# Encoders of a recommender tower: normalised pairs and tile sums given to other items

### What does this kernel compute?

```python
def _ln(x, g, b):
    m = x.mean(-1, keepdims=True)
    v = ((x - m) ** 2).mean(-1, keepdims=True)
    return (x - m) / jnp.sqrt(v + 1e-05) * g + b

def enc(W1, b1, g, be, W2, b2):
    h = jax.nn.gelu(_ln(x @ W1.T + b1, g, be), approximate=False)
    return (h @ W2.T + b2).reshape(Bsz, N, D)
sr = enc(er_W1, er_b1, er_g1, er_be1, er_W2, er_b2)
si = enc(ei_W1, ei_b1, ei_g1, ei_be1, ei_W2, ei_b2)
```

### What was edited?

The last four normalised pairs of the first half (numbers 4 to 7) go from items 1, 3, 4, 5 of M2 of the second layer to items 6, 7 of M3 of the first layer and items 1, 3 of M2. Of the second half's sums, number 3 goes from item 3 to item 2 of M2, and number 5 from item 4 to item 5. Nothing is computed otherwise. Both encoders use the tables.

```diff
         STATS_AT = [{(0, M7, 3): (0,), (0, M7, 4): (1,), (0, M7, 5): (2,), (0, M7, 7): (3,), (0, M6, 0): (4,), (0, M6, 2): (5,),
                      (0, M6, 4): (6,), (0, M6, 6): (7,)},
-                    {(0, M3, 7): (0,), (1, M2, 0): (1,), (1, M2, 1): (2,), (1, M2, 3): (3,), (1, M2, 4): (4, 5), (1, M2, 6): (6, 7)}]
+                    {(0, M3, 7): (0,), (1, M2, 0): (1,), (1, M2, 1): (2,), (1, M2, 2): (3,), (1, M2, 4): (4,), (1, M2, 5): (5,),
+                     (1, M2, 6): (6, 7)}]
...
         NORMS_AT = [{(0, M3, 2): 0, (0, M3, 3): 1, (0, M3, 4): 2, (0, M3, 5): 3,
-                     (1, M2, 1): 4, (1, M2, 3): 5, (1, M2, 4): 6, (1, M2, 5): 7},
+                     (0, M3, 6): 4, (0, M3, 7): 5, (1, M2, 1): 6, (1, M2, 3): 7},
                     {(1, M4, 2): 0, (1, M4, 3): 1, (1, M4, 4): 2, (1, M4, 5): 3,
                      (1, M5, 2): 4, (1, M5, 3): 5, (1, M5, 4): 6, (1, M5, 5): 7}]
```

### What does the profiler show before the change?

The page is one execution under the profiler, slowest core; times in us unless marked ns, Lnnn a source line. Parts: engine busy times, 40 slices in busy tenths (PEclk is TensorE's granted clock), DMA queues, the critical chain, the costliest instruction groups (busy, mean ns, idle before and its releaser), DMA issues. The chain is left out here.

```text
span 2937.7 us, 36288 instructions
## 1 busy us (share of the span) xinstructions
PE 2702.4 (92%) x13688; PEld 2203.8 (75%) x13688; DVE 1718.7 (59%) x2235; ACT 1166.7 (40%) x1697; POOL 292.9 (10%) x261
## 2 busy tenths in 40 slices
PE   7999899999999899979999998599978998969788
PEld 6888688888888688858888887477766777757666
DVE  5478765754497767542223222577644999987254
ACT  3434464234344553222111111355445656553354
POOL 1220212111210212000000000000004000013000
PEclk9999999999999999989999999799998999988899
DMA  8884759796965689553333233988834111132421
GB/s 294 201 229 165 179 156 253 258 284 161 232 211 145 154 221 245 193 189 153 123 129 129 120 123 131 204 223 210 200 113 155 53 50 57 50 116 99 161 104 40
DMA packets 199070, 478.49 MB, mean 163 GB/s; under 512 B 20082, under 2 KB 87666, under 8 KB 185908
## 3 DMA queue, kind: packets, MB, share of 16 engines
q1 hardware_dynamic: 170336, 359.27, 37.7%
q0 software_dynamic: 22576, 77.94, 14.2%
q10 hardware_dynamic: 6052, 39.85, 3.4%
HBM read 355.37 MB, written 90.18 MB: 152 GB/s over the span
## 5 line engine op out<-in xcount | busy, mean ns | idle before, releaser
L51 PE MATMUL enc_acc<-enc_b_hi,enc_w_hi 128*128 128x512 f32 x1792 | 702.7, 392 | 40.7 <-DVE enc_block L592 24.7
L52 PE MATMUL enc_acc<-enc_b_lo,enc_w_hi 128*128 128x512 f32 x1792 | 699.6, 390 | 0.0
L53 PE MATMUL enc_acc<-enc_b_hi,enc_w_lo 128*128 128x512 f32 x1792 | 699.6, 390 | 0.0
L574 DVE TENSOR_TENSOR enc_w_lo<-enc_w_raw,enc_w_hi 128x1024 fp32r<-128x1024 f32 x224 | 295.6, 1320 | 390.7 <-ACT enc_w_hi L454 390.6
L454 ACT ACTIVATE enc_w_hi<-enc_w_raw 128x1024 fp32r<-128x1024 f32 x224 | 236.7, 1058 | 603.7 <-PE enc_acc L53 481.9
L51 PEld LDWEIGHTS enc_acc<-enc_b_hi,enc_w_hi 128*128 128x128 f32 x1792 | 338.1, 189 | 114.0 <-issue 38.1
L52 PEld LDWEIGHTS enc_acc<-enc_b_lo,enc_w_hi 128*128 128x128 f32 x1792 | 338.1, 189 | 71.1 <-issue 1.0
L53 PEld LDWEIGHTS enc_acc<-enc_b_hi,enc_w_lo 128*128 128x128 f32 x1792 | 337.7, 188 | 70.5
L51 PE MATMUL proj_acc<-proj_s_hi,proj_w_hi 128*128 128x512 f32 x512 | 200.3, 391 | 20.3 <-DVE proj_s_lo L826 20.1
L849 DVE TENSOR_SCALAR proj_stage_d<-proj_acc,proj_b_col 128x512 f32<-128x512 f32 x64 | 43.6, 744 | 289.0 <-PE proj_acc L53 289.0
L52 PE MATMUL proj_acc<-proj_s_lo,proj_w_hi 128*128 128x512 f32 x512 | 200.0, 391 | 0.0
(11 more groups left out here) (195 smaller groups left out, 4541.3 us busy)
## 6 DMA issues: line engine op xcount, KB each, us to landing
enc_w_raw<-in_w_enc SPq DMA_DIRECT2D x296, 512.0 KB, 4.9
enc_w_raw<-in_w_enc POOLq DMA_DIRECT2D x88, 512.0 KB, 7.7
qkv<-proj_stage_d SPq DMA_DIRECT2D x32, 1024.0 KB, 3.9
enc_block<-enc_block POOLq DMA_DIRECT2D x60, 512.0 KB, 12.4
proj_s_raw<-s SPq DMA_DIRECT2D x18, 1024.0 KB, 7.9
sup_a_lo<-attn SPq DMA_DIRECT2D x68, 256.0 KB, 3.2
s<-enc_block SPq DMA_DIRECT2D x64, 256.0 KB, 5.9
qkv<-proj_stage_a ACTq DMA_DIRECT2D x16, 1024.0 KB, 3.9
```

The costliest lines, as they stand in the source:

```text
L51: nc.tensor.matmul(out, ah, bh, start=first, stop=False)
L52: nc.tensor.matmul(out, ah, bl, start=False, stop=False)
L53: return nc.tensor.matmul(out, al, bh, start=False, stop=last)
L574: nc.vector.tensor_tensor(w_lo[:, n % WS], in_slot(raw_index(g, p, i)), w_hi[:, n % WS].bitcast(F32), ALU.subtract).then_inc(w_lo_done, 1)
```

### How long did it take before?

| | |
|---|---|
| time, median of three runs (lowest to highest) | 2937.42 us (2933.4 to 2938.31) |
| the profiled execution: its own time, its span | 2939.51 us, 2937.7 us |
| TensorE busy | 2702.4 us (92%) |
| VectorE busy | 1718.7 us (59%) |
| ScalarE busy | 1166.7 us (40%) |
| idle of the encoders' matmuls at L51, most of it ended by | 40.7 us, 24.7 us by VectorE's eviction (L592) |
| encoders' second operand split on VectorE (L580), one | 1292 ns |

### What did the forecast say?

TensorE was taken to bound the encoders, with VectorE ending the wait at two places; waits of 8 us in place of 12.3 and less clock fall gave about 5 us back each, 10 in all: 2927 us, range 2916 to 2938.

### Did it help?

About level: a run takes 0.29% more time than it did.

| | before | after |
|---|---|---|
| median (lowest to highest), 9 runs each | 2937.42 us (2933.4 to 2941.86) | 2945.47 us (2942.34 to 2950.34) |
| ratio after / before, 95% interval | | 1.0029 [1.0018, 1.0039] |
| the profiled execution: its own time, its span | 2939.51 us, 2937.7 us | 2950.34 us, 2948.6 us |

The kernel is 8 us slower, 0.29%. The profiled execution after the change is the highest of its nine, so the two traces lie 10.9 us apart. The lines behind L210 have moved down by one: L575 is L574 of before, L593 is L592, L634 and L636 are L633 and L635, L425, L407, L411 and L394 are L424, L406, L410 and L393.

What follows compares the result with a forecast made beforehand.

Steps and rivals of the forecast that it cites:

- The shortening: Fifth item of M2, both encoders: without the pair and with one sum, the wait shrinks; about 5 us back at each place.
- 6 us there in place of 12.3: Last eviction in the fifth item of M2: 4 us plus 2 us from GpSimd's additions, where 12.3 us were lost.
- 2 us at the start of M2: Start of the second half's first product: a new TensorE wait of about 2 us, as fuller items use up VectorE's lead.
- 4 + 2 us at the last eviction: Fifth item of M2: 4 us for the same last eviction, plus 2 us from GpSimd's additions.
- the squares would no longer stand behind a gelu: Fifth item of M2: after the change it has one sum and no pair, its squares not behind a gelu; no separate size.
- The first of the two full items: Last items of the product before M2: the first receiving a pair takes about 8.6 us on VectorE against 5.4.
- 2 us for GpSimd's work: Last eviction in the fifth item of M2: GpSimd's additions add 2 us to the wait.
- the forecast's reason: Fifth item of M2: VectorE's pair and two sums precede the eviction TensorE needs; fewer ahead shorten the wait, about 10 us in all.
- The way to the other side: Both encoders: earlier pairs empty the lead, two waits of 7 to 8 us replace one, 2946 us; chance of slower 0.06.
- the lead: VectorE's lead over TensorE before M2; items of about 8.6 us against 5.4 use it up.

### Why was the prediction wrong?

**What held.** The forecast said that VectorE ended TensorE's wait in the fifth item of M2, that this wait cost about 12 us in each encoder, and that one pair and one sum fewer in this item would shorten it. The place and the price before the change were right: TensorE's starts lay 11.2 us apart there, at 351.69 and 362.87 us, and the clock fell behind the wait. The shortening did not come as forecast. In the first encoder the starts lay 11.2 us apart again after the change, at 357.30 and 368.49 us; in the second TensorE stood 6.8 and 1.7 us where it had stood 11.6 us, about 2.3 us less with the clock. The forecast had 6 us there in place of 12.3.

**The step that failed: the sizes of the two waits after the change, 2 us at the start of M2 and 4 + 2 us at the last eviction.** The forecast said that the squares would no longer stand behind a gelu. That holds for the fifth item of M2, but in the last item of M3 the moved pair put a gelu ahead of a square; and the sum had no term for the DMA sums that this square releases. Two costs were missing.

First, the wait at the start of M2 was 5.7 and 6.6 us of matmuls (26 and 30 at 0.22 us) and not 2. The first of the two full items was sized well: 8.6 us forecast, 8.55 us measured between two weight splits of VectorE. The next took 9.25 us, as ScalarE made a copy and a square of the other half, 0.95 us each from start to start, between the gelu and the next weights. TensorE stood 3.55 us, and then ran eight matmuls 0.43 us apart and not 0.23. With the copy and the square put ahead of the gelu, and nothing else, the wait was 1.63 us and the clock stayed at 1.00: 2.2 us of matmuls were lost in the first encoder.

Second, the pair in the last item of M3 held back that square, and with it the first of three sums that go one after another by DMA. The first went out at 330.02 us and not at 319.01; VectorE, now free of the pair, stood idle for 6.78 us until the third had landed. The room that the moved pair left was taken by this wait. Behind the same chain GpSimd's four subtractions came in one piece of 10.29 us, since all their pairs were ready, and stood beside VectorE: a sum took 3.58 us there, and in the second encoder a weight split 11.37 us, against 1.22 us alone. The forecast had 2 us for GpSimd's work.

The Trainium skill, SBUF — State Buffer, section "SBUF: two separate sides", says that VectorE with two SBUF inputs and GpSimd take a shared pair of ports for a whole instruction, whichever starts first, and the other is blocked. The 11.37 us beside 9.93 us of subtractions agree that the other is blocked, but here it was for a piece of four instructions, and VectorE's record began first (989.39 us, GpSimd's 989.74 us; GpSimd's times are rough). The same section says that compute does not slow a DMA, except one issued by GpSimd, as these sums are, while a two-port operation of VectorE keeps GpSimd from writing the descriptors. The third sum landed 9.4 us after its issue beside the subtractions, and 10.1 us when they were held back, which agrees that they did not slow it; no row here shows the exception.

**The main cause of the measured time is the new wait at the start of M2, opened by the two pairs put into the last two items of M3, while the wait in the fifth item gave almost nothing back: a late chain of DMA sums and GpSimd's subtractions held it open.** Between two fixed weight splits the change costs 6.6 and 4.5 us in the two encoders; the new wait makes 5.7 and 6.8 us, the old one +0.9 and -2.3 us. Three runs carry this. With only the four pairs moved the kernel took 2950.86 us, 0.52% above before [0.35, 0.69]. With only the sums moved it took 2934.69 us, 0.17% below [0.05, 0.29]: the direction of the forecast's reason, though the same spans fell by only 0.2 and 0.7 us. And with pairs and sums where the change put them, but the copy and the square ahead of the gelu and the subtractions held back behind the wait, it took 2933.26 us, 0.10% below before [0.01, 0.20]. So it is not the moved work as such that cost the time, but the order in which the queues of ScalarE and GpSimd then ran beside it. With the pair of the last item of M3 alone put one item later the kernel took 2941.36 us and not 2945.47; the intervals overlap, and by the spans it is 0.7 of 11.1 us, so the share of this one pair is not settled.

**That the costs behind the second wait hide each other** is argued from the traces, not shown by the times alone. With the squares ahead of the gelu the sum by DMA was out 5.4 us earlier, but the subtractions then blocked a weight split for 10.62 us in the first encoder. With the subtractions held back VectorE waited for the third DMA sum until 360.94 us, where it had been 361.30. With both edits the kernel took 12.2 us less than after the change, against 2.4 and 5.3 us for each. That the surplus is more than chance isn't settled.

**The way to the other side** was named: the earlier pairs empty the lead, and two waits, each with a fall of the clock, replace one. It is what happened, but with 3.55 and 10.8 us of standing in the first encoder and not 7 to 8 each, and the delayed DMA sums were no part of it. That its time, 2946 us, was the measured one within 1 us is luck in part; it had been given a chance of 6%.

What stays open: a wait of 7.1 and 8.8 us was left with both edits. VectorE was idle for 3.78 and 5.53 us of it until the third DMA sum had landed. Whether that sum on VectorE would end it was not tried.

### What carries over to other kernels?

When work is moved out of the item that ends a wait, list for the item that receives it the queue of every engine, in program order, and what each entry releases: here a gelu stood ahead of a square that released a chain of three sums by DMA, and with this chain 11 us later VectorE stood idle in the first encoder for all the room that the moved pair and sum had made. Check also what becomes ready at once: four operations that used to be apart ran in one piece of 10 us, beside which one operation of VectorE took 11.37 us and not 1.22. An engine that is idle in its new schedule waiting for a transfer has gained nothing.

### What did the runs show of the hardware?

- After 3.55 us of standing TensorE's matmuls started 0.43 us apart for eight matmuls, and for twelve in the second encoder; after 1.63 and 1.66 us they kept 0.23 us. Of the price of the first wait, 5.7 us, about 1.6 us was the clock. The length of a wait alone does not decide: after 1.68 us that came behind a wait of 6.83 us they kept 0.23 us (second encoder, after the change), and after 1.68 us behind a wait of 9.53 us twelve started 0.43 us apart (second encoder, the last item's pair one item later).
- Beside GpSimd's subtractions VectorE was either shut out for the whole piece (one weight split of 11.37 us beside four subtractions of 9.93 us) or alternated with them: with the subtractions held back, VectorE's operations beside them took 2.4 and then 3.4 us each and the four subtractions 12.37 us. What decides between the two was not found.
